# A four-quarter gating stage: column sums on VectorE, the row-sum tree on GpSimd, and a new order of work

## What was changed

GpSimd no longer sums over columns; VectorE does that with one reduction. The tree of sums over rows goes from VectorE to GpSimd, with a part of `gate` of its own. Piece 2 is given its codes between the reciprocal and the second half's normalisation. The centring of the next half moves ahead of the largest values of piece 3, and all of VectorE's work on piece 0 of the next quarter moves ahead of `first()`. TensorE and ScalarE get an order to match, and the last quarter's convolution over rows is cut in three around the layer norm's steps. The wait for the last taps moves to the first down product of the feed-forward layer.

```diff
@@ TensorE
+            else:
+                pe.wait_ge(centred, q * 2 + 3)
...
             image_conv(q, 0)
+            totalled_means(q)
             turn_taps(q, 0)
-            totalled_means(q)
+            plane_tiles(q, 0, 1)
             turn_max(q, 1)
-            plane_tiles(q, 0, 1)
-            image_conv(q, 1)
-            turn_taps(q, 1)
-            plane_tiles(q, 1, 1)
-            pe.wait_ge(hw_relu, n + 2)
-            ln_mean(pe, n + 2)
             turn_back(pe, q, 2)
             if not last:
                 turn_piece(pe, q + 1, 0)
             plane_tiles(q, 0, 0)
+            ln_mean(pe, n + 2)
+            turn_taps(q, 1)
+            plane_tiles(q, 1, 1)
+            image_conv(q, 1)
             if last:
+                plane_tiles(q, 1, 0, range(0, 2))
+                pe.wait_ge(hw_relu, n + 2)
+                ln_var(pe, nb(0))
+                plane_tiles(q, 1, 0, range(2, 4))
+                ln_spread(pe, nb(0))
+                plane_tiles(q, 1, 0, range(4, KS))
                 turn_back(pe, q, 3)
-                ln_var(pe, nb(0))
-                plane_tiles(q, 1, 0)
-                ln_spread(pe, nb(0))
@@ GpSimd
-        def row_sums(q):
-            ...
-            nc.gpsimd.tensor_tensor(dst, dst, pairs[2], ALU.add).then_inc(pooled[0][0], 1)
+        def row_sums(q):
+            ...
+            one.did(nc.gpsimd.tensor_tensor(partial(0, 3), rows(0, 3), rows(3, 3), ALU.add))
+            one.wait()
+            one.did(nc.gpsimd.tensor_tensor(partial(0, 1), partial(0, 1), partial(1, 1), ALU.add))
+            one.wait()
+            one.did(nc.gpsimd.tensor_tensor(partial(0, 1), partial(0, 1), partial(2, 1), ALU.add))
+            one.wait()
+            nc.gpsimd.tensor_tensor(view(pool, PN, [1, n], [SLOTS * QB, W]), view(gate, SUMS, [3 * W, n], [1, W]),
+                                    view(XN, (H - 1) * W, [HW, n], [1, W]), ALU.add).then_inc(pooled[0][1], 1)
@@ ScalarE
             ln_std(act, n + 1, 1)
+            spread_scale(act, q, 2)
             keep_weights(act, q, 1)
             keep_turned(act, q, 3)
             image_relu(q, 0)
-            image_relu(q, 1)
-            spread_scale(act, q, 2)
+            if not last:
+                keep_turned(act, q + 1, 0)
+            keep_weights(act, q, 2)
+            ln_square(act, n + 2)
             spread_inverse(act, q, 3)
-            ln_square(act, n + 2)
-            spread_scale(act, q, 3)
             if last:
+                image_relu(q, 1)
+                spread_scale(act, q, 3)
...
             else:
-                keep_turned(act, q + 1, 0)
+                spread_inverse(act, q + 1, 0)
+                spread_scale(act, q, 3)
+                image_relu(q, 1)
+                spread_scale(act, q + 1, 0)
                 image_gate(q)
-                keep_weights(act, q, 2)
-                spread_inverse(act, q + 1, 0)
                 keep_weights(act, q, 3)
@@ VectorE
             ln_rstd(dve, q * 2 + 1)
+            quant_halves(dve, q, 2)
+            quant_codes(dve, q, 2)
             norm_end(q, 1)
             keep_max(q, 0)
             dve.wait_ge(edges_cleared, 16)
             dve.wait_ge(normed, normed_by(q * 2 + 1))
-            pool_columns(q)
+            pool_columns(q, 1)
+            keep_mean(q, 1)
+            quant_scaled(dve, nc.vector, q, 2)
             channel_max(q, 1)
-            keep_mean(q, 1)
-            pool_rows(q, 1)
+            pool_columns(q, 0)
+            row_maxima(q)
             keep_max(q, 1)
-            pool_rows(q, 0)
-            quant_halves(dve, q, 2)
-            quant_codes(dve, q, 2)
-            quant_largest(dve, q, 3)
-            quant_scaled(dve, nc.vector, q, 2)
...
                 norm_start(q + 1, 0)
-            quant_halves(dve, q, 3)
-            quant_codes(dve, q, 3)
-            quant_scaled(dve, nc.vector, q, 3)
+            quant_largest(dve, q, 3)
...
                 quant_largest(dve, q + 1, 0)
+                quant_halves(dve, q, 3)
+                quant_codes(dve, q, 3)
                 quant_halves(dve, q + 1, 0)
+                quant_scaled(dve, nc.vector, q, 3)
+                quant_codes(dve, q + 1, 0)
+                quant_scaled(dve, nc.vector, q + 1, 0)
                 first()
-                quant_codes(dve, q + 1, 0)
                 ln_rstd(dve, q * 2 + 2)
                 second()
-                quant_scaled(dve, nc.vector, q + 1, 0)
                 product()
@@ feed-forward layer, TensorE
             if f == 0:
+                if isinstance(c, int) and c == 0:
+                    pe.wait_ge(cw_kept, NQ + 1)
...
         pe.wait_ge(plane_relu, NQ * 2 + 2)
-        pe.wait_ge(cw_kept, NQ + 1)
         chunk(0, False, True)
```

More of the change, by code:

```diff
@@ L810, in image_conv, with plane_tiles @@
             mm.then_inc(hw_conv, 1)
-        def plane_tiles(q, plane, *kinds):
+        def plane_tiles(q, plane, kind, taps=range(KS)):
+            kinds = (kind,) if 0 in taps else ()
             n = CT * QB
-            if kinds[0] == 1:
+            if kinds == (1,):
                 if plane == 0:
@@ L820, in plane_tiles @@
                     pe.wait_ge(stat_ready, q * 2 + 2)
-            for kind in kinds:
+            if kinds:
                 pe.wait_ge(pooled[kind][plane], q + 1)
[L823 to L828, removed]
+            for t in sorted(range(KS), key=lambda t: t != PAD)[taps.start:taps.stop]:
+                d = t - PAD
+                lo, hi = max(0, -d), min(H, H - d)
+                src = view(pool, (kind * 2 + plane) * PN + (lo + d) * SLOTS * QB, [SLOTS * QB, hi - lo], [1, n])
+                nc.tensor.matmul(banks[2 - plane][:, lo * n:hi * n], band[:, kind * KS + t, PAD:PAD + P], src,
+                                 start=t == PAD and kind == 1, stop=False)
         def plane_halo(q, plane):
@@ L902, in metaformer_kernel @@
         sem("b_split"), sem("up_ready"), sem("gelu_done"), sem("hidden_ready"), sem("down_done"), sem("x2_ready"))
-    TREE = 3 * CT * QB * H
+    TREE, SUMS = 0, 3 * W * CT * QB
     cmax_half = sem("cmax_half")
     def gate_gpsimd(pool_eng):
-        def row_sums(q):
[L909 to L919, removed]
-            nc.gpsimd.tensor_tensor(dst, dst, pairs[2], ALU.add).then_inc(pooled[0][0], 1)
         def channel_total(q):
@@ L928, in channel_total, with rows, partial @@
             nc.gpsimd.tensor_tensor(SQ[:, 0, :], SQ[:, 0, :], SQ[:, 1, :], ALU.add).then_inc(ch_totalled, 1)
+        def row_sums(q):
+            n = CT * QB
+            def rows(a, count):
+                return view(XN, a * W, [HW, n], [W, count], [1, W])
+            def partial(a, count):
+                return view(gate, SUMS + a * W, [3 * W, n], [W, count], [1, W])
+            one = Steps(pool_eng, "row_sum_step", q * 3)
+            pool_eng.wait_ge(edges_cleared, 16)
+            one.did(nc.gpsimd.tensor_tensor(partial(0, 3), rows(0, 3), rows(3, 3), ALU.add))
[6 more added lines that the diff above has]
+                                    view(XN, (H - 1) * W, [HW, n], [1, W]), ALU.add).then_inc(pooled[0][1], 1)
         def total(q):
@@ L943, in quarter @@
             channel_total(q)
-            pool_eng.wait_ge(edges_cleared, 16)
             row_sums(q)
@@ L954, in quarter @@
                 second_total(q + 1)
-                pool_eng.wait_ge(x1_ready, q + 1)
         total(0)
@@ L999, in quarter @@
             image_relu(q, 0)
-            image_relu(q, 1)
-            spread_scale(act, q, 2)
+            if not last:
+                keep_turned(act, q + 1, 0)
+            keep_weights(act, q, 2)
+            ln_square(act, n + 2)
             spread_inverse(act, q, 3)
-            ln_square(act, n + 2)
-            spread_scale(act, q, 3)
             if last:
-                keep_weights(act, q, 2)
-                keep_weights(act, q, 3)
+                image_relu(q, 1)
+                spread_scale(act, q, 3)
                 ln_std(act, nb(0), 0)
                 image_gate(q)
+                keep_weights(act, q, 3)
                 plane_act(q, 0)
@@ L1012, in quarter @@
             else:
-                keep_turned(act, q + 1, 0)
+                spread_inverse(act, q + 1, 0)
+                spread_scale(act, q, 3)
+                image_relu(q, 1)
+                spread_scale(act, q + 1, 0)
                 image_gate(q)
-                keep_weights(act, q, 2)
-                spread_inverse(act, q + 1, 0)
                 keep_weights(act, q, 3)
                 plane_act(q, 0)
-                spread_scale(act, q + 1, 0)
                 plane_act(q, 1)
@@ L1042, in first @@
             dve.wait_ge(plane_gate, q * 2 + 1)
-            dve.wait_ge(pooled[0][0], q + 1)
+            dve.wait_ge(pooled[0][1], q + 1)
             for ct in range(CT):
@@ L1081, in norm_end, with pool_columns, row_maxima @@
             ln_apply(dve, q * 2 + j, XN[:, :, j * TC:(j + 1) * TC])
-        def pool_columns(q):
+        def pool_columns(q, kind):
```

(11 more changed lines are left out.)

## What the kernel has to compute

```python
def _L0_conv_ref(x, ...):                       # x: (64, 512, 7, 7), normalised over channels
    def _zpool(x, axis):
        return jnp.stack([jnp.mean(x, axis=axis), jnp.max(x, axis=axis)], axis=1)
    def _gate(p2, ..., i):                      # 7x7 convolution of 2 planes, batch norm
        ...
        return jax.nn.sigmoid(jnp.maximum(y, 0.0))
    g_hw = _gate(_zpool(x, 1), ..., 0)
    g_ch = _gate(_zpool(x, 3), ..., 1)          # over columns w
    g_cw = _gate(_zpool(x, 2), ..., 2)          # over rows h
    gate = (g_hw[:, None, :, :] + g_ch[:, :, :, None] + g_cw[:, :, None, :]) * (1.0 / 3.0)
    return x * gate

x = x + _L0_conv_ref(_ln_c(x), ...)             # the part that the diff touches
t = _to_tokens(x)
t = t + _L0_ffn_ref(_ln_t(t), ...)              # up and down weights quantised to MXFP4 in the kernel
...                                             # a scan over columns, then an expert layer
```

## The kernel as it stood

| what | value |
|---|---|
| median of 3 runs | 1723.32 us (1722.21 to 1724.2) |
| the profiled execution, its own time | 1722.6 us |
| its span in the trace | 1720.7 us |
| TensorE busy | 1565.1 us (91% of the span) |
| VectorE busy | 1193.8 us (69%) |
| GpSimd busy | 262.0 us (15%) |
| mean granted TensorE clock | 0.942 |

### Its profile

One profiled execution on the slowest core, in us unless ns is written; L12 is line 12 of the kernel. 1 busy time (PEld: TensorE's weight loads), 2 busy tenths in 40 slices (PEclk: granted clock), 3 DMA queues, 4 the chain that ended last, 5 costly groups with the idle time before them and its releaser, 6 DMA issues.

```text
span 1720.7 us, 24962 instructions
## 1 busy us (share of the span) xinstructions
PE 1565.1 (91%) x8954; PEld 1495.5 (87%) x8954; DVE 1193.8 (69%) x1741; ACT 490.1 (28%) x735; POOL 262.0 (15%) x171
## 2 busy tenths in 40 slices
PE   3856768999999999899799999999999999999996
PEld 2644545889999999899789999999999999999996
DVE  5898987787787777699789998545444555554453
ACT  2334252334334343355434334111111111101110
POOL 4432424022222221100123121100000000000000
PEclk9768668999999999899889999999999999999998
DMA  7454121000000000100001010210100014444226
GB/s 175 101 130 112 46 81 39 21 1 0 0 0 0 0 0 25 38 19 18 0 1 38 20 37 19 82 41 28 46 24 24 24 62 62 62 50 62 99 19 57
DMA packets 110790, 71.59 MB, mean 42 GB/s; under 512 B 74212, under 2 KB 102806, under 8 KB 110486
## 3 DMA queue, kind: packets, MB, share of 16 engines
q1 hardware_dynamic: 105943, 70.87, 18.3%
q10 hardware_dynamic: 4800, 0.09, 0.2%
HBM read 56.70 MB, written 16.19 MB: 42 GB/s over the span
## 4 chain that ended last, share of the span: by engine, by line
PE 79%; DVE 14%; issue 3%; ACT 1%; POOL 1%; ACTq 0%; DMA 0%; DVEq 0%; POOLq 0%
PE bank L1630 42%; PE bank L1267 9%; PE bank L1277 9%; PE bank L1448 8%; PE bank L1721 4%; PE bank L827 2%; DVE S L344 1%; PE bank L276 1%; DVE SQ L336 1%; DVE gate L1104 1%; PE bank L310 1%; DVE HL L1340 1%; DVE pool L1087 1%; DVE gate L1125 1%; DVE amax L611 1%
## 5 line engine op out<-in xcount | busy, mean ns | idle before, releaser
L1630 PE MATMUL bank<-xhi,kwh 128*128 (+1 forms) x1024 | 349.9, 342 | 0.3 <-DVEq L2085 0.3
L1630 PE MATMUL bank<-xlo,kwh 128*128 (+1 forms) x1024 | 349.3, 341 | 0.0
L1630 PE MATMUL bank<-xhi,kwl 128*128 (+1 forms) x1024 | 349.0, 341 | 0.0
L2028 DVE TENSOR_TENSOR prod<-sgk,bank 128x392 f32<-128x392 f32 x128 | 71.9, 562 | 271.6 <-ACT sgk L2011 271.6
L2011 ACT ACTIVATE sgk<-bank 128x392 f32<-128x392 f32 x128 | 63.7, 498 | 530.7 <-PE bank L1985 274.5
L1630 PEld LDWEIGHTS bank<-xhi,kwh 128*128 128x128 f32 x1024 | 192.6, 188 | 0.7 <-issue 0.7
L1630 PEld LDWEIGHTS bank<-xlo,kwh 128*128 128x128 f32 x1024 | 192.4, 188 | 0.0
L1630 PEld LDWEIGHTS bank<-xhi,kwl 128*128 128x128 f32 x1024 | 192.2, 188 | 0.0
L1277 PE MATMUL bank<-HH,wq 128*128 128x392 f32 x512 | 183.6, 359 | 1.5 <-DVE HL L1340 1.5
L1267 PE MATMUL bank<-XH,wq 128*128 128x392 f32 x512 | 172.1, 344 | 1.7 <-DVE XH L1072 0.9
L1277 PE MATMUL bank<-HL,wq 128*128 128x392 f32 x512 | 173.4, 339 | 0.0
(11 more groups left out here) (218 smaller groups left out, 3132.3 us busy)
## 6 DMA issues: line engine op xcount, KB each, us to landing
cwraw<-in_L_conv_conv_w SPq DMA_DIRECT2D x16, 576.0 KB, 3.8
kraw<-in_L_ffn_w_gate SPq DMA_DIRECT2D x16, 512.0 KB, 3.4
kraw<-in_L_ffn_w_up SPq DMA_DIRECT2D x16, 512.0 KB, 4.8
y_d<-XC SPq DMA_DIRECT2D x8, 784.0 KB, 3.9
fin<-y_d SPq DMA_DIRECT2D x8, 784.0 KB, 9.4
out<-fin SPq DMA_DIRECT2D x32, 196.0 KB, 7.9
X<-in_x SPq DMA_DIRECT2D x12, 392.0 KB, 5.8
raw<-in_L_ffn_up_kernel SPq DMA_DIRECT2D x8, 512.0 KB, 5.4
```

The lines of the kernel that those rows point to most:

```text
L1630: mm = nc.tensor.matmul(dst, w(t), v(t), start=t == 0 and k == 0, stop=t == n - 1 and k == 2)
L2028: nc.vector.tensor_tensor(prod[:, f, :], sgk[:, f, :], banks[2 + f][:, 0:TC], ALU.mult).then_inc(k_prod, 1)
```

## Measured

Change in run time: -1.8%.

| | before | after |
|---|---|---|
| median, measured side by side | 1723.76 us | 1691.98 us (1691.53 to 1693.21) |
| ratio | | 0.9818, 95% interval 0.9801 to 0.9835 |
| span of the profiled execution | 1720.7 us | 1691.2 us |
| VectorE busy | 1193.8 us | 1179.9 us |
| GpSimd busy | 262.0 us | 251.2 us |

Of the 29.5 us between the two spans, 27.2 us lie ahead of the feed-forward layer, in the four quarters.

What follows compares the result with a forecast made beforehand. VectorE was taken to set the pace in the gate's quarters. Three quarters' 22 us and about 6 us in the last made 28 us, less 3 us for stalls: 1698 us, range 1690 to 1711 us.

Steps and rivals of the forecast that it cites:

- VectorE sets the pace in the quarters: In the gate's quarters VectorE bounds the time, idle twice for long in the second: 2.12 us and 2.85 us.
- The exchange is nearly neutral in VectorE's own work: On VectorE, a row tree of about 3.7 us is replaced by a reduction like the maxima's 3.41 us one.
- About 3 us of stretching go: Row maxima slowed while GpSimd adds (first step 2.98 against 1.54 us); a reduction there instead should save some 3 us.
- Statistics 1 us later, row planes 3 us earlier, the halo's DMAs with them: Row maxima and statistics end about 1 us later, all row planes come 3 us earlier, halo DMAs start earlier.
- The opposite case: GpSimd's row tree and VectorE's adds stretch each other, planes 4 us later: 1731 us; slower by over 0.2% had chance 0.05.
- Piece 2's codes fill the 2.12 us gap: Piece 2's codes, about 2 us, fill VectorE's 2.12 us idle time before the second half is normalised.
- TensorE has about 12 us left; the first gate sum comes near 151.7 us instead of 157.34 us: In the second quarter, only about 12 us of TensorE work remain, so the first gate sum starts near 151.7 us.
- Piece 0's codes, 2 us, no longer behind the gate sum: 2 us of piece 0's work no longer lie behind the first gate sum in a quarter.
- 7.5 us a quarter and 6 us at the end: About 7.5 us for each of three quarters, 22 us; last quarter's centring about 5 us earlier, feed-forward layer about 6 us.
- 3 us taken off for stalls that the new order opens: From the 28 us total gain, 3 us were deducted for stalls that the new order would open.

## Review

### Why the prediction was right, and where it was off

The forecast was 1698 us, in a range of 1690 to 1711 us; measured were 1691.98 us, 31.8 us less than before. The direction and most steps inside a quarter held; the sum was 6 us too cautious.

**The main cause.** In each of the first three quarters VectorE's first gate sum waits for the halo's product on TensorE (the strips from the neighbouring channel tiles), and that product needs two paths to be over. One is what TensorE has left to do behind VectorE's last statistics (the reduction that ends the maxima over channels). The other starts at the last pooled plane: a chain of DMAs, 11.8 us long where TensorE waits for it, that ends with a load of taps which TensorE's order wants ahead of the halo's product. The change brought the time from the statistics to the halo's product from 18.4 to 12.1 us and let the chain of DMAs start 3.7 us earlier. In microseconds behind the centring with which the second quarter starts, from each kernel's timelines:

| kernel | statistics end | last pooled plane | halo's product starts | first gate sum |
|---|---|---|---|---|
| before | 31.5 | 35.3 | 49.9 | 52.4 |
| after | 32.2 | 31.6 | 44.3 | 46.9 |
| exchange of sums alone | 31.4 | 30.9 | 48.3 | 50.7 |
| new order alone | 32.3 | 36.0 | 49.3 | 52.6 |
| after, piece 2's codes late | 31.8 | 31.3 | 52.7 | 56.3 |
| after, plane 0's second half late | 32.2 | 31.6 | 49.3 | 51.8 |
| before, no column sums on GpSimd | 26.7 | 30.4 | 45.1 | 47.5 |

For the kernel before, the columns rest on these rows:

```profile
135.84 0.67 DVE L1138 TENSOR_REDUCE stat<-bank 98x4 f32<-98x512 f32 x1
...
154.88 1.75 PE L834 MATMUL bank<-halo,halo_w 84*128 84x448 f32 x4
```

The exchange alone brings the last plane 4.4 us earlier and leaves TensorE 16.8 us of work behind the statistics: the first gate sum comes 1.7 us earlier, and the program gained 5.2 us. The order alone leaves the last plane late, so the first gate sum comes no earlier (52.6 us); its 9.6 us lie behind that sum, 2.0 us in each of three quarters, and at the end. Both together bring the first gate sum 5.5 us earlier, and the program 31.8 us, more than twice the 14.8 us of the two apart, because each alone leaves the other path in the way. In the last quarter VectorE does not stand still for the gate sum; the feed-forward layer starts behind the last turning of taps, 5.5 us nearer to the quarter's start than before.

**VectorE sets the pace in the quarters.** In part. Ahead of the first gate sum it is TensorE and the DMAs: with one block of 14 matmuls alone (the second half of plane 0's convolution) put back behind the image convolution, VectorE had the same work, waited 8.22 us instead of 2.89 us for the gate, and the program took 21.1 us more. Behind that sum it is VectorE.

**The exchange is nearly neutral in VectorE's own work.** Right: the row sums took 3.7 us, the reduction takes 3.41 us.

**About 3 us of stretching go.** Right, and a little small: the four steps of the row maxima took 8.73 us before and take 4.23 us, 4.5 us less. With GpSimd's column sums left out of the kernel before, they took 5.96 us, the channel maxima ahead of them 1.53 us instead of 3.60 us, and the program 20.5 us less; so GpSimd causes it. The traces show how: before the change VectorE's step of 1344 elements started at 127.15 us, while GpSimd was in this addition, which ended at 128.71 us:

```profile
126.64 2.07 POOL L918 TENSOR_TENSOR gate<-gate,XN 128x448 f32<-128x448 f32 x1
```

The step's own 1.54 us behind that make 130.25 us; it ended at 130.13 us. The two steps of 448 elements behind it come out the same way, 0.63 us of their own behind the addition that they met: 132.30 us, where the first ended at 132.15 us, and 134.49 against 134.34 us. The reductions took 3.41 us whatever GpSimd did. The Trainium skill, "SBUF — State Buffer", section "Who interferes with whom", has this as a lock on a shared pair of ports that a VectorE instruction with two inputs in SBUF contends for and a reduction does not; the traces agree. Not foreseen was that piece 2's scaled product, with two inputs as well, came to stand over GpSimd's additions: 2.14 us instead of 0.63 us (the addition that it met ended at 118.08 us, the product at 118.63 us). VectorE's busy time fell by 3.5 us a quarter (13.9 us in all).

**Statistics 1 us later, row planes 3 us earlier, the halo's DMAs with them.** Right: the statistics end 0.6 us later behind the centring, the last pooled plane is there 3.7 us earlier. The opposite case, in which GpSimd's row tree and VectorE's additions stretch each other until the planes come 4 us later, did not come: the four steps of the tree took 7.2 us on GpSimd, where its column sums had taken 9.0 us, and ended 6.6 us ahead of the last plane.

**Piece 2's codes fill the 2.12 us gap.** Right (0.16 us is left), but 2 us are the smaller part of what they are worth in the new order. TensorE takes its work in order, and piece 2's turning back stands ahead of a convolution and of the mean for the next centring. With the codes put back behind the statistics and TensorE's new order kept, TensorE stood idle for 7.73 us and VectorE for 7.36 us, and the program took 1729.90 us, more than the kernel before.

**TensorE has about 12 us left; the first gate sum comes near 151.7 us instead of 157.34 us.** Right: from the statistics to the halo's product are 12.1 us, 0.72 us of them the wait for the DMA chain, and 104.96 + 46.9 is 151.9 us. That TensorE's order carries it was tested: with the second half of plane 0's convolution alone put back, the halo's product started 5.0 us later.

**Piece 0's codes, 2 us, no longer behind the gate sum.** Right: from the first gate sum to the next centring are 16.21 us against 17.98 us, and with piece 0's codes and product put back behind the gate sums the program took 6.5 us more.

**7.5 us a quarter and 6 us at the end.** The second quarter went from 70.36 to 63.11 us, 7.25 us. From the centring with which the last quarter starts to the feed-forward layer are 53.80 us against 59.31 us, 5.5 us; the layer norm's centring in that quarter, foreseen about 5 us earlier, comes 4.4 us earlier (35.24 against 39.60 us behind its start). Together the layer starts 27.2 us earlier, against 28 us in the sum.

**3 us taken off for stalls that the new order opens.** This is the step that failed: the 27.2 us by which the layer starts earlier hold the stalls already. In the second quarter only one opened behind the statistics, 0.72 us for the tap, and it was in the 151.7 us already. A larger one opened in the last quarter. TensorE, idle for 2.24 us there, ran the second half of plane 0's convolution at half clock (0.50 from 251.6 to 256.0 us), in 7.09 us instead of 4.25 us, and VectorE's centring waited 3.09 us for the mean behind it. That block lies on the chain that ended last, and this quarter gained 5.5 us, not 6.

The measured gain is 6.8 us more than the 25 us forecast. 3 us are this term, from which the 0.8 us go that the layer's start fell short of 28 us. 2.3 us lie behind the layer's start, a stretch that went from 1415.5 to 1413.2 us and that the prediction did not have. The last 2.3 us are between the medians (31.8 us apart) and the two profiled executions (29.5 us apart); the profiled one of the changed kernel, at 1693.21 us, was the slowest of its four.

In the layer's first microseconds TensorE's granted clock was at half, 1.2 GHz, for 5.3 us before and for 3.2 us after. That is worth about 1 us, an estimate from these two lengths; the stretch behind the layer's start spreads from 1413.2 to 1416.5 us over the profiled executions of all the kernels, so the rest is not assigned. Windows of the two kernels (stretch, its length, busy time of PE, PEld, DVE, ACT, POOL, then PEclk, DMA share, GB/s), before and after:

```profile
305.16:310.50 5.34, 5.34 (x17) 5.34 (x18) 3.94 (x6) 1.67 (x2) 0.00 (x0) 0.51 0.24 61
```

```profile
278.00:281.20 3.20, 3.20 (x10) 3.20 (x11) 1.29 (x2) 1.40 (x2) 0.00 (x0) 0.50 0.40 102
```

What stays open: the wait for the last taps was moved into the layer, but was not tried by itself. In both traces the layer starts about 0.8 us behind the turning of the last tap (304.31 to 305.16 us, and 277.24 to 277.98 us), so the move can have brought little. The change also drops a wait of GpSimd for the updated `x`; in both traces its next step there stands 19 to 21 us for ScalarE's square, so that can have brought nothing.

### What to carry to other kernels

Where a step waits for the later of two paths, price both for the change as a whole and for each half of it: here two halves worth 5.2 and 9.6 us alone made 31.8 us together. On an engine that works in order, put what already has its inputs ahead of what must wait, and look for the small product, like piece 2's codes, that holds the queue. When VectorE and GpSimd both add, let VectorE reduce meanwhile, and keep its two-input work for when GpSimd is done.

### What the runs showed of the hardware

The step from VectorE's last plane to the turning of the tap ahead of the halo's product is long and steady: 11.8 us both in the changed kernel and with the new order alone. In the changed one 3.6 us go by from the plane's end to the first read, while two strips are written to DRAM, 4.3 us with the issue of twelve small reads (0.34 us each), and 3.8 us with one load of taps behind them that TensorE's order asks for first.

TensorE's granted clock fell behind short waits inside the quarter. With the new order alone (the sums on their former engines), TensorE had waited 1.63 and 1.75 us with 0.62 us of work between, and ran at half clock after that; the halo's four matmuls took 3.33 us instead of 1.75 us. With plane 0's second half late, 3.11 us of idle time did the same. In the changed kernel's second quarter, where the gap ahead of plane 0's second half is 1.79 us, the clock stayed full; in its last quarter, where that gap is 2.24 us, it fell to half and the block took 7.09 us instead of 4.25 us. The windows of the new order alone, of plane 0 late, and of the changed kernel's second and last quarter:

```profile
150.60:155.30 4.70, 4.63 (x13) 2.82 (x14) 0.00 (x0) 2.41 (x4) 2.68 (x2) 0.50 0.63 184
```

```profile
133.80:136.00 2.20, 2.16 (x4) 1.24 (x5) 2.20 (x2) 0.49 (x1) 0.00 (x0) 0.50 0.11 19
```

```profile
125.20:130.00 4.80, 4.77 (x17) 3.17 (x18) 4.63 (x5) 0.21 (x1) 0.52 (x1) 1.00 0.00 0
```

```profile
251.60:254.00 2.40, 2.37 (x4) 1.46 (x5) 2.37 (x2) 0.00 (x0) 0.52 (x1) 0.50 0.00 0
```
